# A recurrence kernel on one core: the input product in a new order, mask and weight split moved to other engines, more unread products

## The chip, the cores and the metric

The kernel runs on one core of one Trainium2 chip. The metric is the device time of one execution in microseconds (us); a lower time is better. The kernel before took 1662.9 us (median of three runs, 1660.53 to 1663.0 us).

## The reference

Two layers are applied to `x` of shape (2, 1024, 256): 2 sequences, 1024 positions, 256 channels. Each layer adds its result to `x`. Cut to what matters:

```python
# layer one: a modulated linear map, then a gated feed-forward, both operands rounded to 4 bits in blocks of 16
out = einsum('bsi,io->bso', x * ys[:, None, :], weight) * d[:, None, :]
x = x + fp4_linear(silu(fp4_linear(out, w_gate)) * fp4_linear(out, w_up), w_down)
# layer two: a recurrence over the 1024 positions, then one of 32 experts for each position
x_proj = einsum('bli,ig->blg', x, Wk)
def step(carry, xp_t):
    c, h = carry
    f, o, g = split(xp_t + h @ Wr, 3, axis=-1)
    c_new = c * sigmoid(f) + (1.0 - sigmoid(f)) * tanh(g)
    h_new = sigmoid(o) * tanh(c_new)
    return (c_new, h_new), h_new
logits = hs @ router_w.T + router_b
h = relu(hs @ w1 + b1); y_all = relu(h @ w2 + b2)      # for every expert
x = x + y_all[argmax(logits)]
```

## The kernel before, in words

**The work.** The 1024 positions of both sequences are cut into 16 chunks of 64 steps (128 rows: 64 positions of 2 sequences). Layer one of a chunk is dense work over 128 rows. The recurrence is serial: 1024 steps, one after another. Layer two's router and experts are again dense work over the 128 rows of a chunk.

**The order.** All of it is written out by hand for each engine, and semaphores join the engines. The program has three parts. First a prologue: layer one of chunk 0, which also rounds and transposes all the weights of layer one. Then the loop `for c in range(CH): for s in range(STEPS)`: each engine does its part of the recurrence's step `s` of chunk `c`, and then a piece of background work that a table picks by `s`: `layer_one` of chunk `n = c + 1`, and the experts of chunk `m = c - 1` (`layer_two`, and `layer_two_rest` for the chunk before it). Last an epilogue: the experts of chunk 15.

**A step.** TensorE (PE) does `recurrent`: 36 products of 24 columns into the tensor `gates` (L365), first those of the gates g and f, then those of o. ScalarE (ACT) does `gate_functions`: the sigmoid of g and f (L706, into `fold`), for each half m the sigmoid of o (L711) and the tanh of the cell (L714), then `keep_state` (L744). VectorE (DVE) does `cell`: a scan for each half (L966, into `turn`), then the high and low parts of the new state (L947, L955), on which PE's next step waits, and a copy of the cell (L981).

**The input product.** `x_product(n, g, m)` (PE, L354) makes the part `xp_t` of chunk `n` for group g (0 is f, 1 is o, 2 is the gate g) and half m. `keep_xp` (ACT, L690 for group 2 in two halves, L696 for groups 0 and 1) brings it from PSUM into `xp_gf` and `xp_o`, and each group counts one up on `xp_ready`. Within `cell`, DVE copies four steps' worth of it into `gates` ahead of use: `seed_gf` (L938) between the scans and the state, `seed_o` (L943) at the end of the step. For the first steps of the next chunk both stand in step 62.

**Unread products.** `idle(bank, count)` (L509) issues products of 512 columns whose results nobody reads.

**Constants.** `spread` is a mask of 0 and -1e30 by expert that the experts' first product adds for rows that are not routed to it. GpSimd (POOL) makes it in four instructions in the prologue (L263, L270, L273, L276). Then POOL makes the low half of the recurrence's weights, `wr_h[:, LOW]` (L279), after ACT has made the high half (L798) and scaled the weights (L800). PE waits for `consts` before it transposes chunk 0's first operand (L306), and for `wr_split` before it goes on to `turn_hq` (L330).

Of the kernel before, what the change touches and what calls it, by code (L numbers as in the profile page):

```python
# [13 lines left out]
P = 128  # L14
# [13 lines left out]
def build(nc, x, xt, condt, w_mod, w_gu, w_down, wk, wr, router, router_b, w1, b1, w2, b2, out):  # L28
# [22 lines left out]
    with ExitStack() as ctx:  # L51
# [44 lines left out]
        spread = sb("spread", [P, HID], BF16)  # L96
        iota_m = sb("iota_m", [P, E])


# [52 lines left out]
        in_small, in_w1, in_w2 = sem("in_small"), sem("in_w1"), sem("in_w2")  # L152
        in_x, in_xt = sem("in_x"), sem("in_xt")

        consts, cleared, padded, zeroed, ys_ready = sem("consts"), sem("cleared"), sem("padded"), sem("zeroed"), sem("ys_ready")
# [55 lines left out]
        def xp_bank(n, g):  # L211
            return mm_a[:, D:] if g == 1 else mm_b[:, :D] if g == 2 and n == 0 else mm_a[:, :D]

# [46 lines left out]
        @block.gpsimd  # L260
        def _(pool):
            pool.memset(ones[:], 1.0).then_inc(consts, 1)
            pool.memset(spread[:], 1.0).then_inc(consts, 1)  # L263
            pool.iota(iota_m[:], pattern=[[1, E]], base=-E, channel_multiplier=0,
                      allow_small_or_imprecise_dtypes=True).then_inc(consts, 1)
            pool.wait_ge(consts, 3)
            pool.affine_select(out=ident[:], in_=ones[:], pattern=[[1, P]], compare_op=ALU.is_equal,
                               fill=0.0, base=0, channel_multiplier=-1).then_inc(consts, 1)

            pool.affine_select(out=spread[:E], in_=spread[:E], pattern=[[1, HID]], compare_op=ALU.is_ge,  # L270
                               fill=0.0, base=0, channel_multiplier=-(HID // E)).then_inc(consts, 1)
            pool.wait_ge(consts, 5)
            pool.affine_select(out=spread[:E], in_=spread[:E], pattern=[[-1, HID]], compare_op=ALU.is_ge,  # L273
                               fill=0.0, base=HID // E - 1, channel_multiplier=HID // E).then_inc(consts, 1)
            pool.wait_ge(consts, 6)
            pool.tensor_scalar(spread[:], spread[:], -1.0, FAR, ALU.add, ALU.mult).then_inc(consts, 1)  # L276

            pool.wait_ge(wr_high, 1)
            pool.tensor_tensor(wr_h[:, LOW], wr_s[:], wr_h[:, HIGH], ALU.subtract).then_inc(wr_split, 1)  # L279

        @block.tensor
        def _(pe):
# [63 lines left out]
            def x_product(n, g, m):  # L346
                bk = xp_bank(n, g)
                if g == 0 and m == 0:
                    pe.wait_ge(x1_kept, n + 1)
                elif g == 2 and m == 0 and n:  # L350

                    pe.wait_ge(xp_ready, 3 * n + 2)
                for k in range(KD):
                    mm = pe.matmul(bk[:, m * P:(m + 1) * P], wk_s[:, k, g * D + m * P:g * D + (m + 1) * P],  # L354
                                   x1_t[:, k], start=(k == 0), stop=(k == KD - 1))
                if m == KD - 1:
                    mm.then_inc(xp_done, 1)
# [93 lines left out]

            first_places = (0, 1, 11, *range(13, 24), 32, 40, *range(42, 48), 49, *range(51, 55), 59, 60)

            def layer_one(n, s):
# [4 lines left out]
                elif 13 <= s < 24:  # L459
                    gate_up(n, (s - 13) // 4, (s - 13) % 4)  # L460
                elif s == 32:
                    turn_hq(n, 0)
                elif s == 40:
                    turn_hq(n, 1)
                elif 42 <= s < 48:
                    down(n, s - 42)
                elif s == 49:
                    turn_x1(n)
                elif 51 <= s < 55:
                    x_product(n, (s - 51) // 2, (s - 51) % 2)  # L470
                elif s in (59, 60):
                    x_product(n, 2, s - 59)

            def layer_two(m, s):
# [12 lines left out]
                elif s == 50:  # L487
                    out_bias(m)
                elif 55 <= s < 59 or s > 60:
                    i = s - 55 if s < 59 else s - 57  # L490
                    second(m, i // GRP, i % GRP)
# [19 lines left out]
            def background(c, s):  # L511
# [26 lines left out]
                elif c == 1 and 2 <= s < 10:  # L538
                    idle(mm_b, 2)
                elif c and s in (10, 12):  # L540
                    if s == 12 and n < CH:

                        pe.wait_ge(oq_kept, n + 1)
                    idle(mm_a, 2)
                if n < CH:
# [17 lines left out]
                if m >= 0:  # L563
# [12 lines left out]
                    elif s == 12:  # L576
                        if m >= 1:

                            pe.wait_ge(y_cut, m)
                        if m == 0:  # L580
# [13 lines left out]
            for k in range(KD):  # L594
                modulated(0, k)
            pe.wait_ge(consts, 7)
            turn_oq(0)
# [9 lines left out]
            pe.wait_ge(wq_kept, NW)  # L607
            pe.wait_ge(wr_split, 1)
            idle(turn_b, 20)
            turn_hq(0, 0)  # L610

            pe.wait_ge(hh_ready, 3)
            pe.matmul(spare, zeros[:, :P], zeros[:], start=True, stop=True).then_inc(zeroed, 1)
            idle(turn_b, 8)
            turn_hq(0, 1)
            for f in range(KF):
                down(0, f)
            turn_x1(0)
            pe.wait_ge(in_wk, 16)
            for g in range(3):  # L620
                for m in range(KD):
                    x_product(0, g, m)
            for c in range(CH):
                for s in range(STEPS):
# [18 lines left out]
        def _(act):  # L643
# [40 lines left out]
            def keep_xp(n, g, m=None):  # L684

                if m != 1:

                    act.wait_ge(xp_done, 3 * n + max(g + 1, 2))
                if g == 2:
# [67 lines left out]
            def background(c, s):  # L757
                n, m = c + 1, c - 1
                if n < CH:
                    if s == 11:  # L760
                        keep_oq(n)
# [6 lines left out]
                    elif s == 50:  # L768
                        keep_x1(n)
                    elif s == 57:  # L770
                        keep_xp(n, 0)
                    elif s == 58:
                        keep_xp(n, 1)
                    elif s in (61, 62):
                        keep_xp(n, 2, s - 61)
                if c == 0:
# [22 lines left out]
            for cols, scale in ((slice(0, 2 * D), W_SCALE), (slice(2 * D, G3), 2 * W_SCALE)):  # L799
                a = act.activation(wr_s[:, :, cols], wr_s[:, :, cols], ACT.Copy, scale=scale)  # L800
            a.then_inc(wr_high, 1)
            keep_oq(0)
            for i in range(GUW):
# [6 lines left out]
            keep_hq(0, 1)  # L810
            keep_x1(0)
            keep_xp(0, 0)
            keep_xp(0, 1)
            keep_xp(0, 2, 0)
            keep_xp(0, 2, 1)
            for c in range(CH):
# [17 lines left out]
        def _(v):  # L834
# [123 lines left out]
            def cell(c, s):  # L958
# [9 lines left out]
                if ahead is not None:  # L968
                    if ahead == 0:
                        v.wait_ge(xp_ready, 3 * (c + 2))  # L970
                    seed_gf(ahead)
# [9 lines left out]
                v.tensor_copy(fold[:, :, 1, 0].rearrange("p (m b) -> p m b", b=B), cells[:, :, :, NODE - 2]).then_inc(u_kept, 1)  # L981
                if ahead is not None:
                    seed_o(ahead)

# [129 lines left out]
            for p in range(2):  # L1114
                for k in range(LAST + 1):
                    quantise_h(0, p, k)
            modulate(1)
            residual(0)
            v.wait_ge(xp_ready, 3)
# [57 lines left out]
```

## Time and profile before

| what | value |
|---|---|
| median of 3 runs | 1662.9 us (1660.53 to 1663.0) |
| the profiled execution's own time | 1664.15 us |
| its span in the trace | 1662.4 us |
| PE busy | 1565.5 us (94%) |
| PE's weight loads busy | 1310.9 us (79%) |
| DVE busy | 1320.2 us (79%) |
| ACT busy | 1120.1 us (67%) |
| POOL busy | 11.7 us (1%) |
| chain that ended last | PE 80%, ACT 9%, DVE 8% of the span |
| mean granted clock of TensorE | 0.969 of full speed |

The recurrence starts at about 82 us of the span and ends at about 1640 us. All engines work in it side by side, each waits for another once or twice in a step, and no busy share tells which wait ends last. So the trace is read at two scales: the length of a step (from one L365 group to the next on PE), and the stretches in which a step is longer than the others.

### The profile page before, as it was taken

Reading aid. Unit: us, or ns where it says so; the run is one execution under the profiler, and the core shown is the slowest. Engines: PE = TensorE matmul, PEld = TensorE weight load, DVE = VectorE, ACT = ScalarE, POOL = GpSimd, SP = SyncE. Lnnn points to the kernel's source line nnn. Section 1 sums busy time; section 2 is a strip of 40 time slices with the busy share of each in tenths; the row PEclk is TensorE's granted clock in tenths of the full one; section 3 lists DMA queues with packets and bytes.
Section 4 is the critical chain, followed back from the end, with each engine's and each line's share of the span. In section 5 each row is a group of like instructions: output and inputs, shape, how many; then the busy total and the mean of one; then the engine's idle time right before and its main releaser. Section 6 shows DMA issues by size and latency. Waiting matters only on the chain.

```text
span 1662.4 us, 100258 instructions
## 1 busy us (share of the span) xinstructions
PE 1565.5 (94%) x41108; PEld 1310.9 (79%) x41108; DVE 1320.2 (79%) x8596; ACT 1120.1 (67%) x7851; POOL 11.7 (1%) x12
## 2 busy tenths in 40 slices
PE   2699999999999999999999999999999999999998
PEld 1477787888878788887878888788887878888786
DVE  8688887878878787887878778787887878788674
ACT  1267676776767677676767767676676767667674
POOL 2000000000000000000000000000000000000000
PEclk6799999999999999999999999999999999999999
DMA  5000000000000000000000000000000000000000
GB/s 209 7 4 11 4 4 10 4 13 4 14 4 4 13 4 13 4 13 4 4 13 4 13 4 14 4 4 13 4 14 4 14 4 4 10 7 4 7 4 8
DMA packets 9579, 20.98 MB, mean 13 GB/s; under 512 B 1536, under 2 KB 7712, under 8 KB 8864
## 3 DMA queue, kind: packets, MB, share of 16 engines
q1 hardware_dynamic: 9120, 14.58, 2.6%
q8 instruction: 322, 5.28, 1.3%
q14 instruction: 137, 1.12, 0.2%
HBM read 12.48 MB, written 2.10 MB: 9 GB/s over the span
## 4 chain that ended last, share of the span: by engine, by line
PE 80%; ACT 9%; DVE 8%; issue 2%; DMA 0%; SPq 0%; DVEq 0%
PE gates L365 55%; ACT fold L706 5%; PE mm_a L318 3%; PE mm_a L354 3%; PE mm_b L336 3%; DVE state L947 3%; PE mm_a L436 3%; PE mm_b L436 2%; PE mm_b L318 2%; ACT pace L711 2%; PE mm_a L509 2%; DVE turn L966 2%; PE mm_a L286 2%; ACT pace L714 2%; PE mm_b L446 1%
## 5 line engine op out<-in xcount | busy, mean ns | idle before, releaser
L365 PEld LDWEIGHTS gates<-state,wr_h 128*128 128x128 f16 x36864 | 1009.9, 96 | 272.7 <-DVE state L947 253.4
L365 PE MATMUL gates<-state,wr_h 128*128 128x24 f16 x36864 | 1102.5, 174 | 46.0 <-DVE state L947 21.1
L706 ACT ACTIVATE fold<-gates 128x6 f32<-128x6 f32 x2048 | 362.5, 178 | 460.5 <-PE gates L365 441.6
L966 DVE TENSOR_TENSOR_SCAN turn<-fold 128x10 f32<-128x10 f32 x2048 | 370.7, 187 | 230.2 <-ACT fold L706 184.2
L947 DVE SCALAR_TENSOR_TENSOR state<-pace 128x2 f16<-128x2 f32 x2048 | 335.5, 165 | 61.6 <-ACT pace L714 1.0
L714 ACT ACTIVATE pace<-turn 128x2 f32<-128x2 f32 x2048 | 353.8, 173 | 0.4
L711 ACT ACTIVATE pace<-gates 128x2 f32<-128x2 f32 x2048 | 348.9, 171 | 0.0
L955 DVE TENSOR_TENSOR_SCAN state<-pace,state 128x7 f16<-128x7 f32 x2048 | 302.3, 172 | 0.0
L744 ACT ACTIVATE hist<-state 128x8 f16<-128x8 f16 x1024 | 234.6, 229 | 0.3 <-DVE state L955 0.3
L981 DVE COPY fold<-turn 128x4 f32<-128x4 f32 x1024 | 154.9, 151 | 0.0
L446 PE MATMUL mm_b<-w_h,hid_h 128*128 128x256 f16 x768 | 125.5, 275 | 1.2 <-DVE hid_h L1016 1.2
L318 PE MATMUL mm_a<-wgu_t,oq_t 128*128 128x256 f32 (+1 forms) x308 | 75.5, 353 | 0.7 <-ACT wgu_t L651 0.7
L446 PEld LDWEIGHTS mm_b<-w_h,hid_h 128*128 128x128 f16 x768 | 58.6, 96 | 11.3 <-DVE hid_h L1016 1.7
L354 PE MATMUL mm_a<-x_t,wk_s 128*128 128x128 f32 x376 | 64.2, 295 | 0.6 <-ACT x_t L682 0.6
L336 PE MATMUL mm_b<-wdown_t,hq_t 128*128 128x256 f32 x192 | 63.9, 419 | 0.7 <-ACT hq_t L677 0.7
L938 DVE COPY gates<-xp_gf 128x48 f32<-128x48 f32 x256 | 50.1, 196 | 17.7 <-ACT xp_gf L690 17.7
L436 PE MATMUL mm_a<-hist,w_h 128*128 128x128 f16 x744 | 62.6, 221 | 0.0
L1016 DVE TENSOR_TENSOR hid_h<-hid,hid_h 128x256 f16<-128x256 f32 x128 | 52.9, 416 | 12.0 <-ACT hid_h L734 12.0
L436 PE MATMUL mm_b<-hist,w_h 128*128 128x128 f16 x720 | 59.5, 218 | 0.0
L734 ACT ACTIVATE hid_h<-hid 128x256 f16<-128x256 f32 x128 | 51.6, 406 | 0.1
L354 PEld LDWEIGHTS mm_a<-x_t,wk_s 128*128 128x128 f32 x376 | 48.9, 190 | 0.8 <-issue 0.8
L436 PEld LDWEIGHTS mm_a<-hist,w_h 128*128 128x128 f16 x744 | 47.5, 98 | 0.1
(166 smaller groups left out, 1085.5 us busy)
## 6 DMA issues: line engine op xcount, KB each, us to landing
w_s<-in_w SPq DMA_DIRECT2D x2, 2048.0 KB, 14.4
xt_s<-in_xt SPq DMA_DIRECT2D x16, 128.0 KB, 3.0
x_s<-in_x SPq DMA_DIRECT2D x16, 128.0 KB, 2.1
out<-y_s SPq DMA_DIRECT2D x16, 128.0 KB, 2.1
wq_s<-in_w_gu SPq DMA_DIRECT2D x3, 384.0 KB, 6.9
wr_s<-in_wr SPq DMA_DIRECT2D x1, 768.0 KB, 8.9
wk_s<-in_wk SPq DMA_DIRECT2D x1, 768.0 KB, 9.7
wq_s<-in_w_down SPq DMA_DIRECT2D x2, 352.0 KB, 9.5
```

Source lines behind the costliest of these rows:

```text
L318: mm = pe.matmul(bk[:, a0:a1], oq_t[:, k], wgu_t[:, k, n0 * P + a0:n0 * P + a1], start=(k == 0), stop=(k == KD - 1))
L354: mm = pe.matmul(bk[:, m * P:(m + 1) * P], wk_s[:, k, g * D + m * P:g * D + (m + 1) * P], x1_t[:, k], start=(k == 0), stop=(k == KD - 1))
L365: return pe.matmul(sums[:, :, :B], wr_h[:, w, k, g * D + m * P:g * D + (m + 1) * P], state[:, s % 2, part, k, :, 1].unsqueeze(1).to_broadc ...
L436: mm = pe.matmul(dst, w1_h[:, w, k, b0:b0 + P], hist[:, m % 2, a, k], start=False, stop=(a == LOW and k == KD - 1))
L446: mm = pe.matmul(y_sum, hid_h[:, a, q, j * P:(j + 1) * P], w2_h[:, w, b0], start=False, stop=(b0 == NB - 1 and a == LOW), skip_group_check ...
L706: act.activation(fold[:, m * B:(m + 1) * B].rearrange("p b i q -> p b (i q)")[:, :, 4:7], gates[:, m, col:col + 3 * B].rearrange("p (q b) ...
L711: act.activation(pace[:, m, :, 1], gates[:, 2 + m, col:col + B], ACT.Sigmoid, scale=1.0 / GATE_SCALE)
L714: act.activation(pace[:, m, :, 0], cells[:, m, :, NODE - 1], ACT.Tanh).then_inc(tc_ready, 1)
L744: act.activation(hist[:, c % 2, :, :, s::STEPS].rearrange("p a k b -> p (a k) b"), state[:, st % 2, :, :, :, 1].rearrange("p a k b -> p (a ...
L947: v.scalar_tensor_tensor(state[:, at, HIGH, k, :, 1], pace[:, k, :, 1], H_SCALE, pace[:, k, :, 0], ALU.mult, ALU.mult).then_inc(hi_ready, 1)
L955: v.tensor_tensor_scan(run(state[:, at, LOW, k]), run(pace[:, k]), run(state[:, at, HIGH, k]), H_SCALE, ALU.mult, ALU.subtract).then_inc(l ...
L966: v.tensor_tensor_scan(turn[:, m, :B * NODE], half[:, :, 0], half[:, :, 1], 0.0, ALU.subtract, ALU.mult).then_inc(c_ready, 1)
```

## The change

It has four parts.

1. **Order of the input product.** Groups 2 and 0 come first (steps 51 to 54), group 1 (o) last, in steps 60 and 61 in place of 59 and 60. ACT keeps group 2 in steps 57 and 58, group 0 in step 59, group 1 in step 62. In step 62 `seed_gf` waits for two of the three groups, and `seed_o` has a wait of its own for the third. `xp_bank` exchanges the banks to fit, and one expert product moves from step 61 to step 59.
2. **Step 11 and 12.** ACT's `keep_oq` moves from step 11 to 12. On PE the unread products of step 12 go to `mm_b` and wait for `y_cut`, no longer for `oq_kept`.
3. **Constants.** POOL makes only `ident` and a small tile `others` (identity less one). ACT makes `spread` from it in one instruction of 2048 columns, after its work on `wr_h`. DVE makes `wr_h[:, LOW]`, after `modulate(1)` and ahead of `residual(0)`. PE waits for `wr_split` only right ahead of the recurrence.
4. **Unread products ahead of the recurrence.** 18 and 10 where there were 20 and 8, and 3, 2, 2 and 7 more between the later pieces.

```diff
         iota_m = sb("iota_m", [P, E])
+        others = sb("others", [P, E])
...
         in_x, in_xt = sem("in_x"), sem("in_xt")
+        spread_done = sem("spread_done")
...
         def xp_bank(n, g):
-            return mm_a[:, D:] if g == 1 else mm_b[:, :D] if g == 2 and n == 0 else mm_a[:, :D]
+            return mm_a[:, D:] if g == 0 else mm_b[:, :D] if g == 1 and n == 0 else mm_a[:, :D]
...
             pool.memset(ones[:], 1.0).then_inc(consts, 1)
-            pool.memset(spread[:], 1.0).then_inc(consts, 1)
             pool.iota(iota_m[:], pattern=[[1, E]], base=-E, channel_multiplier=0,
                       allow_small_or_imprecise_dtypes=True).then_inc(consts, 1)
-            pool.wait_ge(consts, 3)
+            pool.wait_ge(consts, 2)
             pool.affine_select(out=ident[:], in_=ones[:], pattern=[[1, P]], compare_op=ALU.is_equal,
...
-            pool.affine_select(out=spread[:E], in_=spread[:E], pattern=[[1, HID]], compare_op=ALU.is_ge,
-                               fill=0.0, base=0, channel_multiplier=-(HID // E)).then_inc(consts, 1)
-            pool.wait_ge(consts, 5)
-            pool.affine_select(out=spread[:E], in_=spread[:E], pattern=[[-1, HID]], compare_op=ALU.is_ge,
-                               fill=0.0, base=HID // E - 1, channel_multiplier=HID // E).then_inc(consts, 1)
-            pool.wait_ge(consts, 6)
-            pool.tensor_scalar(spread[:], spread[:], -1.0, FAR, ALU.add, ALU.mult).then_inc(consts, 1)
-
-            pool.wait_ge(wr_high, 1)
-            pool.tensor_tensor(wr_h[:, LOW], wr_s[:], wr_h[:, HIGH], ALU.subtract).then_inc(wr_split, 1)
+            pool.wait_ge(consts, 3)
+            pool.tensor_scalar(others[:], ident[:, :E], -1.0, None, ALU.add).then_inc(consts, 1)
...
                 bk = xp_bank(n, g)
-                if g == 0 and m == 0:
+                if g == 2 and m == 0:
                     pe.wait_ge(x1_kept, n + 1)
-                elif g == 2 and m == 0 and n:
+                elif g == 1 and m == 0 and n:
...
-            first_places = (0, 1, 11, *range(13, 24), 32, 40, *range(42, 48), 49, *range(51, 55), 59, 60)
+            first_places = (0, 1, 11, *range(13, 24), 32, 40, *range(42, 48), 49, *range(51, 55), 60, 61)
...
                 elif 51 <= s < 55:
-                    x_product(n, (s - 51) // 2, (s - 51) % 2)
-                elif s in (59, 60):
-                    x_product(n, 2, s - 59)
+                    x_product(n, 2 - 2 * ((s - 51) // 2), (s - 51) % 2)
+                elif s in (60, 61):
+                    x_product(n, 1, s - 60)
...
                     out_bias(m)
-                elif 55 <= s < 59 or s > 60:
-                    i = s - 55 if s < 59 else s - 57
+                elif 55 <= s < 60 or s > 61:
+                    i = s - 55 if s < 60 else s - 57
                     second(m, i // GRP, i % GRP)
...
                     idle(mm_b, 2)
-                elif c and s in (10, 12):
-                    if s == 12 and n < CH:
-
-                        pe.wait_ge(oq_kept, n + 1)
+                elif c and s == 10:
                     idle(mm_a, 2)
+                elif c and s == 12:
+                    if m >= 1:
+
+                        pe.wait_ge(y_cut, m)
+                    idle(mm_b, 2)
                 if n < CH:
...
                     elif s == 12:
-                        if m >= 1:
-
-                            pe.wait_ge(y_cut, m)
                         if m == 0:
...
                 modulated(0, k)
-            pe.wait_ge(consts, 7)
+            pe.wait_ge(consts, 3)
             turn_oq(0)
...
             pe.wait_ge(wq_kept, NW)
-            pe.wait_ge(wr_split, 1)
-            idle(turn_b, 20)
+            pe.wait_ge(wr_high, 1)
+            pe.wait_ge(spread_done, 1)
+            idle(turn_b, 18)
             turn_hq(0, 0)
...
             pe.matmul(spare, zeros[:, :P], zeros[:], start=True, stop=True).then_inc(zeroed, 1)
-            idle(turn_b, 8)
+            idle(turn_b, 10)
             turn_hq(0, 1)
+            idle(turn_b, 3)
             for f in range(KF):
                 down(0, f)
+            idle(turn_b, 2)
             turn_x1(0)
+            idle(turn_b, 2)
             pe.wait_ge(in_wk, 16)
-            for g in range(3):
+            for g in (2, 0, 1):
                 for m in range(KD):
                     x_product(0, g, m)
+            idle(turn_b, 7)
+            pe.wait_ge(wr_split, 1)
             for c in range(CH):
...
-                    act.wait_ge(xp_done, 3 * n + max(g + 1, 2))
+                    act.wait_ge(xp_done, 3 * n + (3 if g == 1 else 2))
                 if g == 2:
...
                 if n < CH:
-                    if s == 11:
+                    if s == 12:
                         keep_oq(n)
...
                         keep_x1(n)
-                    elif s == 57:
+                    elif s in (57, 58):
+                        keep_xp(n, 2, s - 57)
+                    elif s == 59:
                         keep_xp(n, 0)
-                    elif s == 58:
+                    elif s == 62:
                         keep_xp(n, 1)
-                    elif s in (61, 62):
-                        keep_xp(n, 2, s - 61)
                 if c == 0:
...
             a.then_inc(wr_high, 1)
+
+            act.wait_ge(consts, 4)
+            act.activation(spread[:].rearrange("p (e h) -> p e h", e=E), others[:].unsqueeze(2).to_broadcast([P, E, HID // E]),
+                           ACT.Copy, scale=FAR).then_inc(spread_done, 1)
             keep_oq(0)
...
             keep_x1(0)
+            keep_xp(0, 2, 0)
+            keep_xp(0, 2, 1)
             keep_xp(0, 0)
             keep_xp(0, 1)
-            keep_xp(0, 2, 0)
-            keep_xp(0, 2, 1)
             for c in range(CH):
...
                     if ahead == 0:
-                        v.wait_ge(xp_ready, 3 * (c + 2))
+                        v.wait_ge(xp_ready, 3 * (c + 2) - 1)
                     seed_gf(ahead)
...
                 if ahead is not None:
+                    if ahead == 0:
+                        v.wait_ge(xp_ready, 3 * (c + 2))
                     seed_o(ahead)
...
             modulate(1)
+            v.wait_ge(wr_high, 1)
+            v.tensor_tensor(wr_h[:, LOW], wr_s[:], wr_h[:, HIGH], ALU.subtract).then_inc(wr_split, 1)
             residual(0)
```

**DVE at the end of a chunk.** This is DVE's order, with waits, from the scans of step 62 to the first scan of step 63. Before:

```order
936 L966 SCALAR_TENSOR_TENSOR turn<-fold 128x10 [waits u_kept,gf_ready]
937 L966 SCALAR_TENSOR_TENSOR turn<-fold 128x10 [waits gf_ready]
938 L938 COPY gates<-xp_gf 128x2x4x6 [waits xp_ready]
939 L947 SCALAR_TENSOR_TENSOR state<-pace 128x2 [waits tc_ready] x2
940 L955 SCALAR_TENSOR_TENSOR state<-pace,state 128x7 [waits hi_ready] x2
941 L981 COPY fold<-turn 128x4 [waits c_ready]
942 L943 COPY gates<-xp_o 128x2x4x2
943 L966 SCALAR_TENSOR_TENSOR turn<-fold 128x10 [waits u_kept,gf_ready]
```

With the change:

```order
937 L968 SCALAR_TENSOR_TENSOR turn<-fold 128x10 [waits u_kept,gf_ready]
938 L968 SCALAR_TENSOR_TENSOR turn<-fold 128x10 [waits gf_ready]
939 L940 COPY gates<-xp_gf 128x2x4x6 [waits xp_ready]
940 L949 SCALAR_TENSOR_TENSOR state<-pace 128x2 [waits tc_ready] x2
941 L957 SCALAR_TENSOR_TENSOR state<-pace,state 128x7 [waits hi_ready] x2
942 L983 COPY fold<-turn 128x4 [waits c_ready]
943 L945 COPY gates<-xp_o 128x2x4x2 [waits xp_ready]
944 L968 SCALAR_TENSOR_TENSOR turn<-fold 128x10 [waits u_kept,gf_ready]
```

The order is the same. The first copy's wait is for a lower count now, and the second copy has a wait for the full count.

**ACT at the same place.** These are ACT's last instructions of step 62 and the first of step 63. `fold` is the sigmoid of step 63, `hist` is `keep_state`. Before:

```order
877 L714 ACTIVATE pace<-turn 128x2 [waits c_ready]
878 L744 ACTIVATE hist<-state 128x8 [waits lo_ready]
879 L690 ACTIVATE xp_gf<-mm_a 128x2x2x64
880 L706 ACTIVATE fold<-gates 128x2x3 [waits gf_done] x2
881 L711 ACTIVATE pace<-gates 128x2 [waits o_done]
```

With the change:

```order
878 L712 ACTIVATE pace<-turn 128x2 [waits c_ready]
879 L742 ACTIVATE hist<-state 128x8 [waits lo_ready]
880 L694 ACTIVATE xp_o<-mm_a 128x4x64 [waits xp_done]
881 L704 ACTIVATE fold<-gates 128x2x3 [waits gf_done] x2
882 L709 ACTIVATE pace<-gates 128x2 [waits o_done]
```

What stands last in step 62 was half of group 2, on which `seed_gf` waits, and is group 1, on which `seed_o` waits.

**PE ahead of the recurrence.** `turn<-wr_h` are the unread products, `gates<-state,wr_h` is the first step. Before:

```order
L509 MATMUL turn<-wr_h 128x512 x8
L330 MATMUL mm_b<-ident,hq 128x128 x3
L330 MATMUL mm_b<-ident,hq 64x128
L336 MATMUL mm_b<-wdown_t,hq_t 128x256 x6
L343 MATMUL mm_a<-ident,x 128x128 x2
L354 MATMUL mm_a<-x_t,wk_s 128x128 x8
L354 MATMUL mm_b<-x_t,wk_s 128x128 x4
L365 MATMUL gates<-state,wr_h 128x12x2 x36
```

With the change:

```order
L502 MATMUL turn<-wr_h 128x512 x10
L323 MATMUL mm_b<-ident,hq 128x128 x3
L323 MATMUL mm_b<-ident,hq 64x128
L502 MATMUL turn<-wr_h 128x512 x3
L329 MATMUL mm_b<-wdown_t,hq_t 128x256 x6
L502 MATMUL turn<-wr_h 128x512 x2
L336 MATMUL mm_a<-ident,x 128x128 x2
L502 MATMUL turn<-wr_h 128x512 x2
L347 MATMUL mm_a<-x_t,wk_s 128x128 x8
L347 MATMUL mm_b<-x_t,wk_s 128x128 x4
L502 MATMUL turn<-wr_h 128x512 x7
L358 MATMUL gates<-state,wr_h 128x12x2 x36
```

Fourteen unread products stand now between pieces that follow on each other without them before.

## Rows read from the trace of the kernel before

**Rows 1.** The page, granted clock of TensorE in 40 slices of the span.

```profile
PEclk6799999999999999999999999999999999999999
```

**Rows 2.** Who waited for whom: us in total, times, longest us.

```profile
ACT fold L706 <- PE gates L365: 441.6, 813, 1.1
PEld gates L365 <- DVE state L947: 253.4, 815, 1.3
DVE gates L938 <- ACT xp_gf L690: 17.7, 16, 5.1
```

**Rows 3.** Timeline, end of chunk 0: start us, us, engine, line [idle before].

```profile
174.98 1.07 PE L365 MATMUL gates<-state,wr_h 128*128 128x24 f16 x36
...
176.39 0.61 ACT L690 ACTIVATE xp_gf<-mm_a 128x256 f32<-128x256 f32 x1
...
177.03 0.21 DVE L938 COPY gates<-xp_gf 128x48 f32<-128x48 f32 x1 [0.84 <-ACT xp_gf L690]
...
177.36 1.07 PE L365 MATMUL gates<-state,wr_h 128*128 128x24 f16 x36 [0.86 <-DVE state L947]
...
178.84 1.08 PE L365 MATMUL gates<-state,wr_h 128*128 128x24 f16 x36
```

**Rows 4.** Windows at the end of chunk 1: start:end, length, busy us, PEclk, DMA.

```profile
272.40:275.80 3.40, 2.36 (x66) 1.78 (x63) 2.02 (x16) 2.07 (x14) 0.00 (x0) 1.00 0.01 2
275.80:279.20 3.40, 3.40 (x67) 2.84 (x64) 1.97 (x16) 1.81 (x14) 0.00 (x0) 0.50 0.03 5
```

**Rows 5.** Timeline of PE in that second window.

```profile
275.40 1.12 PE L365 MATMUL gates<-state,wr_h 128*128 128x24 f16 x36
...
279.28 1.06 PE L365 MATMUL gates<-state,wr_h 128*128 128x24 f16 x36
```

**Rows 6.** Line L981, once a step: chunks 1 to 14, and a calm stretch.

```profile
L981 DVE COPY fold<-turn x897: 149/151/155, 180.6 to 1544.5; 128x4 f32<-128x4 f32 x180
...
L981 DVE COPY fold<-turn x28: 149/150/154, 329.0 to 369.3; 128x4 f32<-128x4 f32 x28
```

**Rows 7.** Timeline of DVE and POOL in the first 20 us.

```profile
4.53 0.90 DVE L890 TENSOR_TENSOR xm<-xt_s,ys 128x256 f32<-128x256 f32 x1 [1.52 <-DMA xt_s<-in_xt]
5.22 1.96 POOL L273 TENSOR_SCALAR_AFFINE_SELECT spread<-spread 32x2048 bf16<-32x2048 bf16 x1
5.35 1.84 DVE L1073 TENSOR_TENSOR ys<-ys 128x4 f32<-128x4 f32 x1
7.44 2.38 DVE L1078 TENSOR_TENSOR wmod<-wmod_s 128x512 f32<-128x512 f32 x1
...
16.14 3.28 POOL L279 TENSOR_TENSOR wr_h<-wr_s,wr_h 128x1536 f16<-128x1536 f32 x1 [6.86 <-ACT wr_s L800]
...
17.42 2.03 DVE L858 TENSOR_SCALAR q_scale<-q_amax 128x16 f32<-128x16 f32 x1
```

**Rows 8.** Timeline, the same kinds of DVE instructions with POOL at rest.

```profile
43.13 0.18 DVE L858 TENSOR_SCALAR q_scale<-q_amax 128x32 f32<-128x32 f32 x1
...
45.39 0.69 DVE L870 TENSOR_TENSOR q_near<-q_xn,q_unit 128x512 f32<-128x512 f32 x1
...
70.44 0.42 DVE L890 TENSOR_TENSOR xm<-xt_s,ys 128x256 f32<-128x256 f32 x1
```

**Rows 9.** Timeline of ACT and PE in the prologue.

```profile
13.02 1.57 ACT L798 ACTIVATE wr_h<-wr_s 128x1024 f16<-128x1024 f32 x2
...
29.11 1.09 PE L300 MATMUL turn<-ident,hq 128*128 128x128 f32 x4 [6.07 <-DVE hq L873]
```

**Rows 10.** Timeline of PE and DVE at the end of the prologue.

```profile
69.85 1.89 PE L509 MATMUL turn<-wr_h 128*128 128x512 f16 x8
...
72.91 2.86 PE L336 MATMUL mm_b<-wdown_t,hq_t 128*128 128x256 f32 x12 [0.73 <-ACT hq_t L677]
75.87 0.42 DVE L934 TENSOR_TENSOR x<-mm_b,x_s 128x256 f32<-128x256 f32 x1 [5.01 <-PE mm_b L336]
...
81.78 1.05 PE L365 MATMUL gates<-state,wr_h 128*128 128x24 f16 x36 [1.50 <-DVE gates L938]
```

## The prediction

> **What bounds the kernel now.** I read the page first. Its clock row [rows 1] shows the full clock almost everywhere; only the prologue stands at 6 and 7 tenths, and a single digit of 9 can hide a short fall. Then I read who waited for whom [rows 2]. Two waits belong to every step: ScalarE's for TensorE and TensorE's for VectorE. They say that a step is one loop PE, ACT, DVE, PE, so that what any of the three does late in this loop makes the step longer. The third row is of another kind: VectorE waits 16 times for the input product, at most 5.1 us. Once is in the prologue; the other 15 times are the ends of the chunks 0 to 14, (17.7 - 5.1) / 15 = 0.84 us each.
>
> Next, the length of a step. A calm stretch has 28 copies L981 from 329.0 to 369.3 us, 27 steps in 40.3 us: 1.493 us. Over chunks 1 to 14 there are 896 steps in 1363.9 us [rows 6]. Calm steps would take 896 x 1.493 = 1337.7 us, so 26.2 us lie in longer steps. The timeline shows where. At the end of chunk 0 one step takes 177.36 - 174.98 = 2.38 us, the next 1.48 us [rows 3]. The chain is to be seen there: ACT's copy of the last half of group 2 begins at 176.39 us, only after its own part of step 62; DVE's seed L938 stands ahead of the new state, waits 0.84 us for it, and PE gets the state late. One such step costs 2.38 - 1.49 = 0.89 us.
>
> The last view is the windows. At the end of chunk 1, PE is busy for only 2.36 of 3.40 us, and the granted clock of the next 3.4 us is 0.50, which is 1.2 GHz [rows 4]. There two steps take 279.28 - 275.40 = 3.88 us in place of 2.98 [rows 5]. So **the stall is paid twice** at such a boundary: by itself and by the clock that falls behind it.
>
> In the prologue VectorE is nearly always busy, and the rest follows it. Four of its instructions are strangely long [rows 7]: L1073 ends at 7.19 us, as POOL's L273 does at 7.18; L858 ends at 19.45, as POOL's L279 does at 19.42. With POOL at rest the same kinds are short [rows 8]. VectorE is held until GpSimd's instruction ends.
>
> **The change, part by part.**
>
> *Order of the input product.* The first seed of the next chunk now needs groups 2 and 0, kept by step 59, three steps ahead. Its wait of 0.84 us goes, 15 times. By PE's own step the gain is 15 x 0.89 = 13.3 us. What is late next is group 1: ACT's copy of it takes the place of the one that begins at 176.39 and takes about 0.61 us [rows 3], and `seed_o` waits for it at the end of the step. Queued behind this wait on DVE is the scan of step 63, and on PE the products of o. In row terms the copy ends at 177.00. Without the stall PE would begin the step at 174.98 + 1.49 = 176.47, and the products of g and f are 24 of 36, some 0.7 of its 1.07 us; so o comes up at 177.17. The seed starts at about 177.03 and is a copy of 16 columns, which I estimate at 0.18 from L858's row [rows 8]: 177.21 and a signal. That is late by 0.05 to 0.1 us. Bounds: 0 (it hides in the step's other waits) and 0.35 (the whole delay and in chunk 0 the weight split behind it on DVE). I take 0.1, as the sum of the rows lies nearest to it: 15 x 0.1 = 1.5 us. **Net gain 11.8 us.**
>
> *The clock.* Of the 26.2 us, the stalls of the 14 boundaries in this stretch are 14 x 0.89 = 12.5. The other 13.7 hold the clock's falls and small excesses of other steps: I leave 4 us with those (0.3 a chunk, steps such as the one with both unread and expert products, which the change doesn't touch). So the falls cost about 9.7 us. Bounds: nothing returns, or 14 x 0.90 = 12.6 us [rows 5]. Without the stall the steps there are as full as others, in which the clock holds. **Gain 9.7 us.** The Trainium skill (TensorE: Matmul & The Clock Gate, "Why this matters for your kernels") ties a fall of the clock to idle gaps between bursts that are much longer than the 0.86 us that PE waits in rows 3. By that the stall would not be the cause, and the falls would stay; this is a rival below.
>
> *Constants and weight split.* POOL keeps three short instructions. VectorE gets back 0.90 - 0.42 = 0.48 (L890), 1.84 - 0.18 = 1.66 (L1073), 2.38 - 0.69 = 1.69 (L1078, 512 columns against L870) and 2.03 - 0.18 = 1.85 (L858) [rows 7, 8]: 5.7 us, all of it ahead of a chain that VectorE sets. Against that stand two added instructions. ACT makes `spread`, 2048 columns; L798's two instructions have 1536 columns in 1.57 us [rows 9], so some 2.1 us. Behind it on ACT is the copy of chunk 0's first operand, and behind that PE's L300, which waits for VectorE until 29.11 [rows 9], or 23.4 after the shift. ACT's work on the weights starts at 13.02 (it waits for the weights to land, so it may not move) and takes twice 1.57, so `spread` ends at about 18.3. Over 5 us of cover remain; even at twice its price it is hidden. DVE makes the low half in 1536 columns: three times L870's 512 is 3 x 0.69 = 2.1 us [rows 8], at most POOL's own 3.28 us [rows 7]. It lies in the 5.01 us that DVE waits ahead of L934 [rows 10], so it costs nothing at either bound. If ever that cover were gone, it would cost its full length once. **Gain 5.7 us**, bounds 0 and 5.7; I take 5.6.
>
> *Unread products ahead of the recurrence.* 18 + 10 is 20 + 8 again. One product takes about 1.89 / 8 = 0.24 us at full clock, 0.22 from start to start [rows 10]. The 3 and the twice 2 stand where PE waits for ACT or DVE (0.73 us ahead of L336, and two like it). The last 7 take 1.5 us, and PE waits 1.50 us ahead of the first step [rows 10]. So 0 to 0.1 us; I take 0. The 1.2 GHz stretch of the prologue can lie elsewhere once all starts earlier, which moves the end of the prologue by up to 0.7 us either way: that goes into the range.
>
> *Steps 11, 12 and 59.* ACT's copy one step later is still a step ahead of its reader in step 13, and `y_cut` has been up since step 11. PE's count of products stays. Nothing.
>
> **Sum.** 11.8 + 9.7 + 5.6 = 27.1 us. From the profiled execution's 1664.15 us that gives 1637.1. It stands 1.25 us above the median of the runs shown, so I predict **1635.8 us**, rounded to 1636.
>
> **The rivals.**
>
> *A. The falls of the clock stay.* For it speaks the skill's rule, and that 14 boundaries have one in the same place. Against it: the window ahead of each has PE busy at 2.36 of 3.40 us, and at the end of chunk 0, with the same stall but longer unread products beside it, the clock held. Time: 1636 + 9.7 = 1645.7 us.
>
> *B. The wait moves instead of going.* `seed_o` waits as long as `seed_gf` did and PE's o with it. Price: 0.35 to 0.84 us, 15 times; at 0.6 it is 9 us in place of 1.5: 1643.5 us. For it: the same copy on ACT, in the same slot. Against: it is waited for 0.6 us later in the step.
>
> *C. The prologue gives nothing.* VectorE's long instructions would be its own, or ACT's `spread` would hold PE. Time: 1641.6 us. Against it are the two pairs of ends that agree within 0.03 us.
>
> *D. Slower: the clock falls more often.* The mechanism is PE's half clock in the steps 57 to 63, where the product for o, the seed's wait and the experts' products come together. A step at 1.2 GHz costs 3.88 / 2 - 1.49 = 0.45 us. Today about two a chunk are so. With eight, the six more cost 15 x 6 x 0.45 = 40 us, against 17.4 us of the other gains: 1662.9 - 17.4 + 40 = 1685.5 us. It decides the sign from about three more than today in each chunk (15 x 3 x 0.45 = 20 us). Against it: these steps carry the same products as before and no longer a gap.
>
> *E. The change doesn't do what it says.* The count awaited by the first seed would have to come with the last copy on ACT; the order shows it three steps earlier. I give it no chance of its own; it would be 1636 + 11.8 + 9.7, or 1657.5.
>
> **How the numbers follow.** Forecast 0.77, A 0.08, B 0.07, C 0.05, D 0.02, E 0.01. The forecast's own range comes from its bounds: clock +2.9 and seed +1.5 better give 1631.5; seed worse by 3.7 us gives 1639.7, the prologue's clock 0.7 and the spread of single runs a little more. The range reaches on toward C and B: 1631.5 to 1642. Measuring tells 0.2% (3.3 us) from no change. Faster by more than that are all cases but D: 0.97; within it 0.01; slower 0.02.
>
> **What would show it.** In the profile after: the wait of L938 for ACT only once; the copy for o followed by a short wait of the second seed or none; 64 steps of chunks 1 to 14 in about 95.9 us in place of 97.4; windows at the chunk ends all at 1.00; VectorE's L1073, L1078 and L858 counterparts at 0.18, 0.69 and 0.18; the first step at about 76.2 us in place of 81.78. Wrong it would be with windows at 0.50 at the chunk ends (A, D), with PE waiting ahead of o in step 63 (B), or with a first step later than 80 us (C).

## The result, and the profile after

The changed kernel takes **1635.37 us** (median of 4 runs, 1635.26 to 1635.51), the kernel before beside it 1661.95 us. The ratio is 0.9842 (95% interval 0.9828 to 0.9856). The forecast was 1636.0 us, with a range of 1631.5 to 1642. The profiled executions stand at 1664.15 and 1635.26 us, 28.9 us apart, with spans of 1662.4 and 1633.5 us.

The page of the changed kernel, its busy times and clock:

```profile
PE 1558.7 (95%) x41120; PEld 1304.0 (80%) x41120; DVE 1315.4 (81%) x8597; ACT 1119.6 (69%) x7852; POOL 1.1 (0%) x8
...
PEclk6899999999999999999999999999999999999999
```

POOL went from 11.7 to 1.1 us. Shares of the other engines hardly moved: they do the same work in a shorter span.

Who waited for whom, in the changed kernel (us in total, times, longest):

```profile
ACT fold L704 <- PE gates L358: 417.9, 811, 1.0
PEld gates L358 <- DVE state L949: 244.7, 834, 0.6
...
DVE gates L940 <- ACT xp_o L694: 5.2, 1, 5.2
DVE gates L945 <- ACT xp_o L694: 2.7, 15, 0.2
ACT pace L709 <- PE gates L358: 2.5, 15, 0.2
```

L940 is the first seed, L938 in [rows 2]. It waited 16 times and waits once now, in the prologue. The 15 waits moved to the second seed (L945) and shrank from 0.84 to 0.18 us. The last row is their echo: 15 times ScalarE waits 0.17 us for the products of o.

The timeline shows how, at the end of chunk 2 (all three engines):

```profile
361.71 0.63 ACT L694 ACTIVATE xp_o<-mm_a 128x256 f32<-128x256 f32 x1
...
361.80 1.27 PE L358 MATMUL gates<-state,wr_h 128*128 128x24 f16 x36
...
362.38 0.18 DVE L945 COPY gates<-xp_o 128x16 f32<-128x16 f32 x1 [0.18 <-ACT xp_o L694]
...
362.96 0.17 ACT L709 ACTIVATE pace<-gates 128x2 f32<-128x2 f32 x1 [0.17 <-PE gates L358]
...
363.45 1.07 PE L358 MATMUL gates<-state,wr_h 128*128 128x24 f16 x36
```

Step 63's products take 1.27 us in place of 1.07, as those of o stand still for the seed, and the step takes 363.45 - 361.80 = 1.65 us. The calm step is 1.49 us. In [rows 3] the long step took 2.38 us.

Windows over the end of chunk 1 in the changed kernel (columns as in rows 4):

```profile
264.80:268.20 3.40, 3.25 (x95) 2.57 (x92) 2.18 (x17) 2.27 (x16) 0.00 (x0) 1.00 0.01 2
268.20:271.60 3.40, 3.40 (x96) 2.82 (x93) 2.30 (x18) 2.22 (x17) 0.00 (x0) 1.00 0.02 5
```

PE is busy for 3.25 us where it was for 2.36 [rows 4], and the clock that follows is 1.00. None of the 15 chunk ends has a window at 0.50 now; 14 had one.

The line of the cell's copy, L981 before, over the same 897 copies and over 28 calm ones:

```profile
L983 DVE COPY fold<-turn x897: 149/150/154, 173.4 to 1515.6; 128x4 f32<-128x4 f32 x180
...
L983 DVE COPY fold<-turn x28: 149/150/152, 321.8 to 362.0; 128x4 f32<-128x4 f32 x28
```

14 chunks take 1342.2 us in place of 1363.9 [rows 6], 95.9 us each.

In the prologue, VectorE's four instructions and the two that took over the constants:

```profile
4.40 0.43 DVE L892 TENSOR_TENSOR xm<-xt_s,ys 128x256 f32<-128x256 f32 x1 [1.45 <-DMA xt_s<-in_xt]
4.74 0.15 DVE L1077 TENSOR_TENSOR ys<-ys 128x4 f32<-128x4 f32 x1
...
5.14 0.68 DVE L1082 TENSOR_TENSOR wmod<-wmod_s 128x512 f32<-128x512 f32 x1
...
13.42 0.17 DVE L860 TENSOR_SCALAR q_scale<-q_amax 128x16 f32<-128x16 f32 x1
...
64.89 1.75 DVE L1123 TENSOR_TENSOR wr_h<-wr_s,wr_h 128x1536 f16<-128x1536 f32 x1
69.50 0.42 DVE L936 TENSOR_TENSOR x<-mm_b,x_s 128x256 f32<-128x256 f32 x1 [2.85 <-PE mm_b L329]
```

```profile
15.10 1.89 ACT L802 ACTIVATE spread<-others 128x2048 bf16<-128x2048 f32 x1
```

The four have their short lengths [rows 8], the mask takes 1.89 us on ScalarE and ends at 16.99 us, and the weight split takes 1.75 us in a rest that was 5.01 us and still has 2.85 us left. The recurrence's first step begins at 75.43 us, where it was 81.78 [rows 10].

### The profile page after: what moved, and what is told of

Read it like the earlier page. It is cut to its first block, busy times and chain, and to the rows that moved or that the text cites. A ratio compares the mean times of both kernels' runs of the same rounds, so it can differ in the third digit from the quotient of the medians.

```text
span 1633.5 us, 100266 instructions
## 1 busy us (share of the span) xinstructions
PE 1558.7 (95%) x41120; PEld 1304.0 (80%) x41120; DVE 1315.4 (81%) x8597; ACT 1119.6 (69%) x7852; POOL 1.1 (0%) x8
## 3 DMA queue, kind: packets, MB, share of 16 engines
q14 instruction: 137, 1.12, 0.2%
## 4 chain that ended last, share of the span: by engine, by line
PE 81%; ACT 8%; DVE 8%; issue 2%; DMA 0%; SPq 0%; DVEq 0%
PE gates L358 56%; ACT fold L704 5%; PE mm_a L311 3%; PE mm_a L347 3%; PE mm_b L329 3%; DVE state L949 3%; PE mm_a L429 3%; PE mm_b L429 2%; DVE turn L968 2%; PE mm_b L311 2%; ACT pace L709 2%; PE mm_b L502 2%; PE mm_a L502 1%; ACT pace L712 1%; PE mm_b L439 1%
## 5 line engine op out<-in xcount | busy, mean ns | idle before, releaser
L940 DVE COPY gates<-xp_gf 128x48 f32<-128x48 f32 x256 | 49.8, 195 | 5.2 <-ACT xp_o L694 5.2
```

## The experiments

Ten variants ran, and the changed kernel once more beside the last two. A time is given with its ratio to the kernel before on the same chip, since the kernel before itself took 1661.95 to 1665.3 us in the four comparisons. The changed kernel's ratio was 0.9842. Falls of the clock, the length of the recurrence and its first step are read from one profiled execution of each.

**One part alone.** The order of the input product on the kernel before, with steps 11 and 12, constants and unread products left as they were:

```diff
-            return mm_a[:, D:] if g == 1 else mm_b[:, :D] if g == 2 and n == 0 else mm_a[:, :D]
+            return mm_a[:, D:] if g == 0 else mm_b[:, :D] if g == 1 and n == 0 else mm_a[:, :D]
...
-                    x_product(n, (s - 51) // 2, (s - 51) % 2)
+                    x_product(n, 2 - 2 * ((s - 51) // 2), (s - 51) % 2)
...
-                        v.wait_ge(xp_ready, 3 * (c + 2))
+                        v.wait_ge(xp_ready, 3 * (c + 2) - 1)
```

> The kernel before with the new order of the input product alone. Theory (the stall of a chunk's last steps is paid twice, by itself and by the clock behind it): the wait of the first seed goes from 15 chunk ends, the second seed waits 0.2 us, and no window at a chunk's end stands at 0.50; gain about 15 x 0.89 - 15 x 0.15 + 10 = 21 us, so about 1641 us. Rival (the clock falls for another reason): the stall goes, the falls stay, about 1651 us. If the order alone loses the clock at step 12, where the unread products still wait for ScalarE's copy, windows there stand at 0.50 and the time is over 1645 us.

Measured: 1643.66 us, ratio 0.9872 (0.9858 to 0.9887), 21.6 us below the kernel before. From the first to the last copy of the cell the recurrence takes 1535.9 us; it took 1557.6. No chunk end and no step 12 has a window at 0.50. So the order alone carries some four fifths of the gain by the medians, and the recurrence is as short as in the changed kernel (1534.4 us there, 1535.5 in a repeated profile). The shift of steps 11 and 12 is not needed for the clock. The first step begins at 81.91 us, as before the change.

The constants alone (the mask on ScalarE, the split on VectorE, PE's wait for it right ahead of the recurrence):

> The kernel before with the mask on ScalarE and the weight split on VectorE alone; the chunk ends stay as they were. Theory: the first step of the recurrence starts 5.7 us earlier, the falls of the clock stay; about 1656 us. Rival (VectorE's long instructions are its own): the first step starts within 1 us of 81.8 us, about 1662 us.

Measured: 1656.58 us, ratio 0.9949 (0.9932 to 0.9966), 8.7 us below the kernel before. The first step begins at 76.08 us, 5.7 us earlier, as expected. The difference of the medians is 3 us more than that. The spans of the two profiled executions, 1655.9 and 1662.4 us, differ by 6.5: the 5.7 us, and one chunk end less with a fall of the clock (13 in place of 14). The kernel before stood high in this comparison, at 1665.3 us against 1661.95 in the first.

**The stall and the clock apart.** Six unread products in the stalled step of the kernel before. They begin new sums in the bank in which the experts' sum is gathered. This kernel's output is off from the reference by a relative error of 0.048; no run shows why. It serves only to tell what PE's rest costs in time:

```diff
                     background(c, s)
+                    if s == STEPS - 2 and 0 < c < CH - 1:
+                        idle(mm_b, 6, D)
```

> The kernel before with six unread products of 256 columns in step 62 of the chunks 1 to 14: the stall of 0.89 us stays, but TensorE is busy in it. Theory: the clock holds at the chunk ends and the wait of the first seed stays at 0.84 us each; gain about 10 us, so 1652 us. Rival (the fall comes from something else than TensorE's rest in that gap): the windows stay at 0.50, about 1662 us.

Measured: 1655.41 us, ratio 0.9944 (0.9929 to 0.9958), 9.9 us less. Timeline of PE and windows at the end of chunk 1 in this kernel:

```profile
272.32 1.07 PE L365 MATMUL gates<-state,wr_h 128*128 128x24 f16 x36
273.25 0.49 PE L446 MATMUL mm_b<-w_h,hid_h 128*128 128x256 f16 x3
273.57 0.82 PE L509 MATMUL mm_b<-wr_h 128*128 128x256 f16 x6
274.71 1.06 PE L365 MATMUL gates<-state,wr_h 128*128 128x24 f16 x36 [0.32 <-DVE state L949]
```

```profile
83.80:87.20 3.40, 3.40 (x67) 2.44 (x64) 2.26 (x16) 2.41 (x18) 0.00 (x0) 0.50 0.03 7
...
271.90:275.30 3.40, 3.01 (x73) 2.37 (x70) 1.82 (x15) 2.36 (x14) 0.00 (x0) 1.00 0.03 7
275.30:278.70 3.40, 3.32 (x97) 2.75 (x94) 2.25 (x17) 2.20 (x17) 0.00 (x0) 1.00 0.03 5
```

The stalled step is as long as ever, 274.71 - 272.32 = 2.39 us, but PE is busy in it, and the clock holds at all 14 ends. The recurrence takes 1547.8 us, 9.8 us less. The first window shown stands at the first steps of the recurrence: this profile has a fall there that the kernel before's has not, and two of these steps are together 0.7 us longer for it. So the 14 falls together cost about 10.5 us. The stall is untouched and only PE's rest in it is gone, so this shows their cause: without that rest there is no fall at the chunk ends.

**The wait put back** into the changed kernel:

```diff
-                        v.wait_ge(xp_ready, 3 * (c + 2) - 1)
+                        v.wait_ge(xp_ready, 3 * (c + 2))
```

> The changed kernel in which the first seed of the next chunk waits for all three groups again, one number. Theory: the stall is back 15 times (about 0.75 us each over the changed kernel's 0.15) and with it the clock's falls at 14 chunk ends: 1635.4 + 11 + 10 = about 1657 us. Rival (the falls came from the old order of the products): only the stall is back, about 1647 us.

Measured: 1652.73 us, ratio 0.9928 (0.9913 to 0.9942), between the two. The stall is back 15 times: the steps at a chunk's end cost 0.88 us over calm ones in place of 0.14, 11.1 us in all. The clock fell at 6 ends only. So neither 1657 nor 1647 us came true: the falls are back in part. Windows at two ends of this kernel (PE busy, clock):

```profile
265.90:269.30 3.40, 2.36 (x67) 1.00 0.01 2
269.30:272.70 3.40, 3.40 (x99) 1.00 0.02 5
...
459.20:462.60 3.40, 2.36 (x67) 1.00 0.00 0
462.60:466.00 3.40, 3.40 (x66) 0.50 0.02 5
```

PE waits for the same 0.96 us at both ends; the clock held once and fell once. So the stall makes a fall possible, not certain. Why the old order had one at 14 ends and this one at 6 stays open: the products beside the stall and the length of a chunk both differ, and no run took them apart.

**GpSimd and VectorE.** First the mask back on GpSimd, then the weight split back, each in the changed kernel:

> The changed kernel with the mask made by GpSimd again in its four instructions, everything else as changed. Theory (VectorE is held until a GpSimd instruction ends): the first steps of VectorE's chain are long again, 0.5 + 1.7 + 1.7 = 3.8 us, so the first step of the recurrence comes at 79.2 us in place of 75.4 us and the time is 3.8 us longer than the changed kernel's. Rival (VectorE's long instructions had another cause): less than 1 us longer.

> The changed kernel with the low half of the weights made by GpSimd again. Theory: GpSimd's one instruction holds one of VectorE's for up to 3.3 us in the middle of the chain that sets the prologue; the first step comes 2 to 3.3 us later. Rival: it comes within 0.5 us, as VectorE's instructions there are long ones that overlap it, and the 1.75 us that VectorE spends on the split itself in the changed kernel would then be the same thing in another place.

Measured with the mask back: 1638.35 us, ratio 0.9844 (0.9829 to 0.9858), first step at 79.48 us, 4.05 us later than in the changed kernel's profile (3.4 later than in a repeated one, whose first step is at 76.06). VectorE's instructions at 4.31, 5.35 and 7.44 us take 1.12, 1.84 and 2.38 us again. Measured with the split back: 1637.71 us, ratio 0.984 (0.9825 to 0.9854), first step at 77.77 us, 2.3 us later (1.7 by the repeated profile). There the timeline has:

```profile
14.51 3.12 POOL L275 TENSOR_TENSOR wr_h<-wr_s,wr_h 128x1536 f16<-128x1536 f32 x1 [12.59 <-ACT wr_s L801]
...
14.72 3.06 DVE L873 TENSOR_SCALAR q_unit<-q_unit 128x256 f32<-128x256 f32 x1
```

A 0.29 us instruction of VectorE takes 3.06 us; GpSimd's ends at 17.63 and VectorE's at 17.78 us. It is another instruction than before (L858 there), since all came earlier. But not every instruction that meets GpSimd's is held. In the kernel before, two ran at their usual length beside L279, which lasts from 16.14 to 19.42 us [rows 7]:

```profile
16.51 0.42 DVE L897 TENSOR_TENSOR o_s<-mm_a,demod 128x256 f32<-128x256 f32 x1
16.97 0.42 DVE L856 TENSOR_REDUCE q_amax<-o_s 128x16 f32<-128x256 f32 x1
```

The Trainium skill (SBUF — State Buffer, "Who interferes with whom") says that the two engines share a pair of ports. By it a VectorE instruction in a mode that uses both ports and a GpSimd instruction exclude one another for a whole instruction, one with two SBUF inputs contends with GpSimd's reads, and one with at most one SBUF input outside these modes does not contend. The trace agrees: L873 took 3.06 us in place of 0.29, while L897, one of whose inputs is the PSUM bank `mm_a`, and the reduction L856 kept their 0.42 us.

The changed kernel itself was not in this comparison. Nearest to it is the variant of the next paragraph, 1635.7 us with its first step at 75.91 us. Over that one the mask on GpSimd costs 2.65 us and the split 2.0 us. For the mask 3.8 us were expected. Its first step is 3.6 us later, but from the last copy of the cell to the end its profiled execution took 19.9 us, where the other took 22.0.

**The unread products ahead of the recurrence** as before (20 and 8, without the other 14):

> The changed kernel with the unread products ahead of the recurrence as in the kernel before (20 and 8, none of the 14 others). Theory: they stand in waits, so the first step comes within 0.7 us of 75.4 us (only where the 1.2 GHz stretch lies can move it) and the time is the changed kernel's within 0.7 us. Rival (they keep the clock up): without them a window ahead of or in the first steps stands at 0.50, and the time is 1 us or more longer.

Measured: 1635.7 us (1635.1 to 1636.71), ratio 0.9826 (0.981 to 0.9843), first step at 75.91 us. The repeated profile of the changed kernel has its first step at 76.06 us, so the 0.5 us are within what its own executions differ by. The last 1.2 GHz stretch of the prologue ends at about 62 us (60 in the changed kernel), and no window in the first steps of the recurrence is at 0.50. The fourteen products do nothing that these runs can show.

**What is left at a chunk's end.** The next edit moves the second seed:

```diff
-                elif s == STEPS - 1 and c + 1 < CH:
-                    pe.wait_ge(o_seeded, (c + 1) * (STEPS // SEED) + 1)
+                elif s == 0:
+                    pe.wait_ge(o_seeded, c * (STEPS // SEED) + 1)
...
-                if ahead is not None:
-                    if ahead == 0:
-                        v.wait_ge(xp_ready, 3 * (c + 2))
+                if ahead:
                     seed_o(ahead)
+                elif s == STEPS - 1 and c + 1 < CH:
+                    v.wait_ge(xp_ready, 3 * (c + 2))
+                    seed_o(0)
```

> The changed kernel with the second seed (group o) of the next chunk at the end of step 63 in place of step 62, and TensorE's wait for it in step 0 of the next chunk. Theory (what is left at a chunk's end, 0.14 us, is TensorE's o waiting for this seed, which waits 0.18 us for ScalarE's copy): step 63 takes 1.49 us like the others, 15 x 0.14 = 2.1 us faster, 1633.3 us. Rival (the rest is the copy on ScalarE itself, 0.63 us ahead of its next sigmoid): the 0.14 us stay.

Measured: 1632.77 us (1632.37 to 1634.37), ratio 0.9812 (0.9797 to 0.9826). PE at the same place as above:

```profile
361.92 1.08 PE L358 MATMUL gates<-state,wr_h 128*128 128x24 f16 x36
362.85 0.49 PE L439 MATMUL mm_b<-w_h,hid_h 128*128 128x256 f16 x3
363.42 1.07 PE L358 MATMUL gates<-state,wr_h 128*128 128x24 f16 x36
```

Step 63 takes 1.50 us, and the chunk ends cost less than 0.1 us in all in place of 2.2. So the copy on ScalarE costs nothing here by itself. The variant with the unread products as before took 1635.7 us in the same comparison, 2.9 us more.

**Fewer unread products in full steps**, alone and together with the last edit, beside the changed kernel on the same chip:

```diff
-                        idle(mm_b, 2)
+                        idle(mm_b, 1 if s == 42 else 2)
...
-                        idle(mm_a, 2)
+                        idle(mm_a, 1 if 43 < s < 59 else 2)
...
-                    idle(mm_a, 2)
+                    idle(mm_a, 2 if c == 1 else 1)
```

> The changed kernel with one unread product in place of two in step 10 of the chunks 2 to 15 and in eleven steps of chunk 15, where expert products stand beside them and a step takes 1.66 us. Theory (TensorE's queue is over-full by 0.17 us there, one product of 0.22 us less brings 1.49 us): 14 x 0.17 + 10 x 0.17 = about 4 us faster than the changed kernel. Rival (the second one keeps the clock): windows at 0.50 in these stretches, 0 to 5 us slower than that.

> The changed kernel with the second seed at the end of step 63 and one unread product in place of two in the steps that expert products fill. Theory: the two gains add, 2.1 + 4 = about 6 us faster than the changed kernel. Rival: taking both leaves TensorE with less to do at some place and the clock falls there, 1 us for each fall.

> The changed kernel itself beside the other two of this call, for the comparison on one chip: 1635 to 1639 us, no window at 0.50 at the end of a chunk.

Measured: 1632.56 us (0.9813, 0.9798 to 0.9827), 1628.72 us (0.979, 0.9776 to 0.9805) and the changed kernel 1636.94 us (0.9836, 0.982 to 0.9853). So 4.4 and 8.2 us below the changed kernel. In chunk 15, step 10 aside, the edit touches ten steps (42, 44 to 47, 49 and 51 to 54). Step 10 and these take 1.49 us in both, except step 42 with 1.55. No fall of the clock stands in either recurrence. The combined version beats both kernels: its recurrence takes 1529.1 us from first to last copy of the cell, against 1535.5 us in the changed kernel's profile of the same comparison. The rest of the 8.2 us is prologue and end, whose 1.2 GHz stretches lie elsewhere in each execution: in these runs the time from the last copy of the cell to the end of the span was 19.9 to 22.1 us with the same instructions.

## Why the prediction was right, term by term

- **The stall**, predicted at 15 x 0.89 less 15 x 0.1 = 11.8 us. Measured 11.1 us, by the wait put back. The wait that took its place was found where the prediction put it, and was somewhat larger: 0.14 us a chunk's end in place of 0.1. So this term was 0.7 us too large in all; the wait lay within the bounds of 0 and 0.35.
- **The clock**, predicted at 9.7 us. Filling the gap took 9.8 us off the recurrence, with one fall elsewhere that cost 0.7, so the 14 falls cost about 10.5 us and this term was some 0.8 too small. The prediction found it as a remainder, and had left 4 us to small excesses of other steps; in the kernel before, the steps 10, 16 and 33, the largest of these, take 3.3 us in chunks 1 to 14. That PE's rest in the stall is the cause is shown by that run. The Trainium skill (TensorE: Matmul & The Clock Gate, "Why this matters for your kernels") ties a fall to idle gaps much longer than the wait in this kernel. The trace differs: PE waited 0.96 us at the end of chunk 1, busy for 2.36 of 3.40 us, and the clock fell [rows 4]. The measurement decides. My wording, that the clock holds once the steps are full, held in the changed kernel. In the kernel with the later second seed one fall came in the middle of a chunk, behind step 48, which has no background work and in which PE waits 0.42 us. The changed kernel has that wait at the same step, and its clock held.
- **The constants**, predicted at 5.6 us. Measured 5.7 us alone by the first step of the recurrence, and 3.4 to 4.05 and 1.7 to 2.3 us for the two halves put back one by one. ScalarE's mask was bounded at 2.1 us and took 1.89; VectorE's split was expected at 2.1 and took 1.75, both under cover. The prediction's sentence that VectorE is held until GpSimd's instruction ends is too wide: L897 and L856 were not held, the four instructions that it counted were.
- **The unread products ahead of the recurrence**, predicted at 0 with 0.7 us either way for where the 1.2 GHz stretch lies. Measured within 0.5 us.
- **Steps 11 and 12**, predicted at nothing, and the order alone did not need them. Step 59 of chunk 15 was listed among the things that cost nothing: it lost two unread products and with them 0.17 us (1.67 us before, 1.49 after). PE's count of products did not quite stay, then.
- **The sum**, 27.1 us against 28.9 us between the profiled executions. The prologue gave 0.75 us more than its 5.6 (the first step came 6.35 us earlier in this profile, 5.7 in the repeated one). The recurrence gave 23.2 us against 21.5, of which 1.1 us is what the repeated profile of the same kernel differs by: there it takes 1535.5 us, a gain of 22.1. The terms as measured, 11.1 for the stall, about 10.5 for the clock and 0.17 for step 59, add up to 21.8. The end of the program took 0.6 us longer than before. Against the medians (1661.95 and 1635.37) the change is 26.6 us. That 27.1 lies so near is in part luck: the stall was sized 0.7 us too large and the clock 0.8 too small.

Rival B happened in small: the wait did move, at a fifth of its length. Rivals A, C and D did not happen.

## What to carry to other kernels

Where one step in many is long, ask twice what it costs: once for the wait, and once for what TensorE's rest does to its clock in the steps behind. A transfer between loops can often be split so that only its last part is late, and that part should be the one that is read last; then its reader's slot is the next thing to move. Work given to GpSimd because it is free can hold an instruction of VectorE until it ends, so it belongs where VectorE has nothing on the path, or on ScalarE.

## What I had not expected

With the wait put back, the same rest of PE (0.96 us, busy 2.36 of 3.40 us) left the clock at 1.00 at one chunk's end and brought it to 0.50 at another. The fall thus depends on more than the rest itself. By the lengths of the steps behind a chunk's end, one fall costs 0.4 to 1.2 us in the kernel before and 0.6 to 1.0 us with the wait put back. Whether the count of falls is what makes a kernel's times spread is not shown: the kernel before spread by 2.5 us in its first four runs, but the changed one, with no fall in its recurrence, spread by 0.25 us in four runs and by 1.8 in the repeated four.

Unread products are not free where a step is full: two of 512 columns beside three expert products of 256 made a step 1.66 us long, one made it 1.49.
